# One cross-attention of a four-layer kernel, rebuilt as a pipeline with normalised heads, folded value weights and split float32 products

**Trace summary.** How to read it: one execution, slowest core, us unless ns; L and a number is a source line. 1 busy time by engine, 2 the same in 40 slices (tenths; PEclk the granted TensorE clock), 3 DMA queues, 4 the chain that set the end, 5 groups by cost and what they waited for, 6 DMA issues and landing times. The chain is left out here.

```text
span 2906.2 us, 46437 instructions
## 1 busy us (share of the span) xinstructions
PE 2450.2 (84%) x15998; PEld 1876.4 (65%) x15999; DVE 1614.9 (56%) x3750; ACT 1095.6 (38%) x1906; POOL 643.3 (22%) x558
## 2 busy tenths in 40 slices
PE   4999735799994999896999999996957987889998
PEld 3666423699993666685666666665845765766667
DVE  5666376666667444565555555554665665432227
ACT  2555322444441444322555555552213554212211
POOL 2000000222221000211333333332224441430014
PEclk7999566899997999998999999998977999799999
DMA  2000120200001000001000000000000000331112
GB/s 77 6 5 4 44 70 0 98 8 8 8 1 58 1 1 1 6 1 75 2 2 2 2 2 2 2 0 31 1 3 5 6 4 30 145 121 45 46 38 82
DMA packets 34960, 75.60 MB, mean 26 GB/s; under 512 B 8625, under 2 KB 28721, under 8 KB 31618
## 3 DMA queue, kind: packets, MB, share of 16 engines
q1 hardware_dynamic: 31746, 65.31, 6.2%
q0 software_dynamic: 3072, 8.39, 0.9%
HBM read 57.17 MB, written 16.52 MB: 25 GB/s over the span
## 5 line engine op out<-in xcount | busy, mean ns | idle before, releaser
L942 DVE TENSOR_REDUCE nmax<-PS 128x4 f32<-128x512 f32 (+1 forms) x320 | 168.9, 578 | 171.6 <-PE PS L690 165.5
L1468 POOL TENSOR_TENSOR STAT<-STAT,MHALF 128x4 f32<-128x4 f32 x128 | 128.8, 1007 | 273.5 <-DVE STAT L1642 272.7
L1054 ACT ACTIVATE pT<-PS 128x512 f32<-128x512 f32 x256 | 149.7, 600 | 101.8 <-PE PS L713 101.0
L1641 DVE TENSOR_REDUCE STAT<-QT 128x4 f32<-128x512 f32 x128 | 87.4, 683 | 128.3 <-ACT QT L1703 128.3
L374 PE MATMUL PS<-IDENT,xn 128*128 128x128 f32 x224 | 38.6, 354 | 130.8 <-DVE xn L321 71.5
L2551 PE MATMUL PS<-EXP_routed,XT_routed 128*128 x312 | 142.1, 599 | 2.3 <-DVE XT_routed L2628 2.3
L734 PE MATMUL PS<-pT,vs 128*32 128x128 f32 (+1 forms) x2048 | 130.8, 300 | 0.4 <-ACT avT L1064 0.4
L1523 PE MATMUL PS<-WREG,XS 128*128 128x512 f32 x256 | 123.5, 605 | 8.8 <-DVE QT L1650 8.8
L1951 ACT ACTIVATE H<-PS 128x512 f32<-128x512 f32 x64 | 38.2, 598 | 230.2 <-PE PS L1882 230.2
L563 POOL TENSOR_TENSOR hrstd<-hvar,MHALF 128x16 f32<-128x16 f32 x32 | 92.9, 2905 | 142.3 <-DVE hvar L906 142.3
L374 PEld LDWEIGHTS PS<-IDENT,xn 128*128 128x128 f32 x224 | 37.0, 191 | 132.7 <-DVE xn L321 72.4
(11 more groups left out here) (367 smaller groups left out, 6910.2 us busy)
## 6 DMA issues: line engine op xcount, KB each, us to landing
EXP_routed<-experts SPq DMA_DIRECT2D x8, 1536.0 KB, 11.7
WREG<-weights SPq DMA_DIRECT2D x4, 1536.0 KB, 8.9
rows_in<-ZERO SPq DMA_DIRECT2D x1, 4992.0 KB, 16.2
XG_routed<-rows_in SPq DMA_DIRECT2D x39, 128.0 KB, 2.1
rows_out<-Y_routed SPq DMA_DIRECT2D x39, 128.0 KB, 1.7
WREG<-weights SPq DMA_DIRECT2D x2, 2129.0 KB, 11.2
WREG<-weights SPq DMA_DIRECT2D x2, 2048.5 KB, 9.4
WREG<-weights SPq DMA_DIRECT2D x2, 1089.0 KB, 6.8
```

The lines of the kernel that those rows point to most:

```text
L942: ins = dve.tensor_reduce(dst, S[:, :, lo:hi], AX, ALU.max, negate=True)
L1054: act.activation(pT[:, u % PB, :], PS[2 + u % 2][:, :], ACT.Exp, scale=float(HD) ** -0.5).then_inc(p_exp.sem, 1)
L1468: pool.tensor_tensor(qrstd[:, m % 2, :], qvar[:, m % 2, :], MHALF[:, 0:4], ALU.pow).then_inc(rstd_out.sem, 1)
L1641: ch.link(dve.tensor_reduce(qsum[:, m % 2, :], SQ[:, m % 2, :].rearrange("p (h c) -> p h c", h=4), AX, ALU.add))
```

**Starting point.**

| | before |
|---|---|
| median of three runs | 2910.68 us |
| the profiled execution's own time | 2907.97 us |
| its span in the profile | 2906.2 us |
| TensorE busy (PE) | 2450.2 us, 84% |
| TensorE weight loads (PEld) | 1876.4 us, 65% |
| VectorE busy (DVE) | 1614.9 us, 56% |
| ScalarE busy (ACT) | 1095.6 us, 38% |
| GpSimd busy (POOL) | 643.3 us, 22% |
| third cross-attention: load of `Wo` issued, last output product begun | at 1362.9 us, at 1972.7 us |
| ScalarE square of one 128x512 item (L1703), mean | 595 ns |
| GpSimd 128x4 power (L1468) and 128x512 normalise (L1474), mean | 1007 ns and 1039 ns |

**Task.**

```python
def rmsnorm(x, g, eps=1e-5):
    return x * jax.lax.rsqrt(jnp.mean(jnp.square(x), axis=-1, keepdims=True) + eps) * g
# x is layer-normed first; heads are split off the last axis
q = rmsnorm((x   @ Wq).heads, gq)      # Wq 256 x 2048
k = rmsnorm((ctx @ Wk).heads, gk)      # Wk 128 x 2048
v = (ctx @ Wv).heads                   # Wv 128 x 2048
o = softmax(q @ k.T / sqrt(128)) @ v
x = x_before + tanh(gate) * (o.merged @ Wo)   # Wo 2048 x 256
```

**Change tried.**

`big_attention(4, 2, "rms")` is replaced by `normed_attention(4, 2)`. Its output weights are now loaded during the norm block ahead of it, and the weights of the feed-forward network after it during the attention. `Wv` comes transposed and is multiplied with `Wo` once, head by head (`NHI`, `NLO`); probabilities are then multiplied with the context itself. Query projection, key projection, probabilities times context, and the output product go in three passes over high and low float32r parts. Keys are normalised as before; the queries' squares are summed by matmuls with a column of ones, and their reciprocal root is put into the scale of the exponent, one activation for each head. The work is a pipeline of 8 steps a turn, across turns. The core of the diff:

```diff
-        def big_attention(s, tg, kind):
-...
+        def normed_attention(s, tg):
+            W, STEP = 2, 8
+            UNITS = 8
+            OFF = dict(x_high=-6, x_low=-5, ctx_high=-4, ctx_low=-3, queries=0, squares=0, keys=0, key_squares=0, key_sums=0,
+                       key_rstd=0, query_sums=1, query_var=1, query_rstd=1, scale_keys=1, turn_keys=2, keys_out=2, scores=3,
+                       subtract=3, exponent=3, sums=4, normalise=4, turn_probs=4, probs_high=4, probs_low=4, rows_high=-4, rows_low=-3, values=5, high=5, low=5,
+                       project_out=6, add=14)
+...
+            def earlier(eng, cnt, i, n, back):
+                if n >= back:
+                    eng.wait_ge(cnt.sem, cnt.at(i, n - back + 1))
+                elif not (isinstance(i, int) and i == 0):
+                    eng.wait_ge(cnt.sem, cnt.at(i - 1, STEP + n - back + 1))
+...
+                @block.gpsimd
+                def _(pool):
+                    for n in range(8):
+                        pool.wait_ge(wq_hi.sem, wq_hi.at(0, n + 1))
+                        pool.tensor_tensor(part_of(WQL, n), part_of(wq, n), part_of(WQH, n).bitcast(F32),
+                                           ALU.subtract).then_inc(wq_lo.sem, 1)
+...
+                    run(pool, dict(normalise=(normalise, STEP), query_rstd=(query_rstd, STEP), key_rstd=(key_rstd, STEP),
+                                   x_low=(x_low, 1), ctx_low=(ctx_low, 1), rows_low=(rows_low, 1)))
+                @block.tensor
+                def _(pe):
+...
+                    for n in range(UNITS):
+                        for j in range(2):
+                            h = 2 * n + j
+                            ins = pe.matmul(PS[n][:, j * DIM:(j + 1) * DIM], wvT[:, h * P:(h + 1) * P], WO[:, h, :], start=True, stop=True)
+                        ins.then_inc(v_ps.sem, 1)
+...
+                    def queries(i, u, r):
+...
+                        earlier(pe, sq_done, i, u, 1)
+                        for j in range(2):
+                            h = 2 * u + j
+                            dst = PS[5][:, j * WT:(j + 1) * WT]
+                            passes = [(m[:, k * 2048 + h * P:k * 2048 + (h + 1) * P], x[:, r, k, :])
+                                      for k in range(KD) for m, x in ((WQH, XHI), (WQH, XLO), (WQL, XHI))]
+                            for n, (m, x) in enumerate(passes):
+                                ins = pe.matmul(dst, m, x, start=(n == 0), stop=(n == len(passes) - 1))
+                        ins.then_inc(q_ps.sem, 1)
+                    def query_sums(i, u, r):
+                        pe.wait_ge(sq_done.sem, sq_done.at(i, u + 1))
+                        earlier(pe, rstd_in, i, u, 1)
+                        for n in range(4):
+                            j, b = divmod(n, 2)
+                            at = 4 * (u % 2) + n
+                            ins = pe.matmul(PS[1][:, at:at + 1], SQQ[:, u % 2, j * WT + b * TOK:j * WT + (b + 1) * TOK], ONES[:, 0:1],
+                                            start=True, stop=True)
+                        ins.then_inc(q_sums.sem, 1)
+                    def keys(i, t, r):
+...
+                        earlier(pe, k_scaled, i, t, 2)
+                        for n, (c, m) in enumerate(((CTH, WKH), (CTH, WKL), (CTL, WKH))):
+                            ins = pe.matmul(PS[6 + t % 2][:, :], c[:, r, b, :], part_of(m, part), start=(n == 0), stop=(n == 2))
+                        ins.then_inc(k_ps.sem, 1)
+                    def turn_keys(i, t, r):
+                        pe.wait_ge(k_scaled.sem, k_scaled.at(i, t + 1))
+                        earlier(pe, pT_sb, i, t, 3)
+                        for c in range(4):
+                            ins = pe.transpose(PS[2][:, c * P:(c + 1) * P], KN[:, t % 2, c * P:(c + 1) * P], IDENT[:, :])
+                        ins.then_inc(kT_ps.sem, 1)
+                    def scores(i, t, r):
+...
+                        earlier(pe, s_sub, i, t, 1)
+                        for c in range(4):
+                            ins = pe.matmul(PS[0][:, c * P:(c + 1) * P], QT[:, part % 2, c, b * TOK:(b + 1) * TOK],
+                                            KT[:, t % 4, c * P:(c + 1) * P], start=True, stop=True)
+                        ins.then_inc(s_ps.sem, 1)
+                    def turn_probs(i, t, r):
+                        pe.wait_ge(p_norm.sem, p_norm.at(i, t + 1))
+...
+                    def values(i, t, r):
+...
+                        earlier(pe, av_sb, i, t, 1)
+                        for n, (m, x) in enumerate(((CRH, PHI), (CRH, PLO), (CRL, PHI))):
+                            ins = pe.matmul(PS[3][:, :], m[:, r, t % 2, :], x[:, t % 2, :], start=(n == 0), stop=(n == 2))
+                        ins.then_inc(av_ps.sem, 1)
+                    def project_out(i, t, r):
+...
+                        for c in range(4):
+                            cols = slice(c * P, (c + 1) * P)
+                            for n, (u, m) in enumerate(((UHI, NHI), (UHI, NLO), (ULO, NHI))):
+                                ins = pe.matmul(dst, u[:, t % 2, cols], m[:, 4 * part + c, :], start=(t == c == n == 0),
+                                                stop=(t >= STEP - 2 and c == 3 and n == 2), skip_group_check=True)
+                        ins.then_inc(out_ps.sem, 1)
+                    run(pe, dict(scores=(scores, STEP), turn_keys=(turn_keys, STEP), values=(values, STEP), queries=(queries, STEP),
+                                 keys=(keys, STEP), turn_probs=(turn_probs, STEP), query_sums=(query_sums, STEP),
+                                 project_out=(project_out, STEP)))
+                @block.vector
+                def _(dve):
+...
+                    run(dve, dict(add=(add, 1), sums=(sums, STEP), subtract=(subtract, STEP), low=(low, STEP), scale_keys=(scale_keys, STEP),
+                                  query_var=(query_var, STEP), key_sums=(key_sums, STEP), probs_low=(probs_low, STEP)), start_of_period, end_of_period)
+                @block.scalar
+                def _(act):
+...
+                    def exponent(i, t, r):
+                        part, b = divmod(t, 2)
+                        act.wait_ge(s_sub.sem, s_sub.at(i, t + 1))
+                        act.wait_ge(rstd_out.sem, rstd_out.at(i, 2 * part + 2))
+                        for c in range(4):
+                            pr = PR[:, t % 2, c * P:(c + 1) * P]
+                            at = 2 * (c % 2) + b
+                            ins = act.activation(pr, pr, ACT.Exp, scale=qrstd[:, 2 * part + c // 2, at:at + 1])
+                        ins.then_inc(p_exp.sem, 1)
+...
+                    run(act, dict(keys_out=(keys_out, STEP), high=(high, STEP), exponent=(exponent, STEP), queries=(queries, STEP),
+                                  squares=(squares, STEP), key_squares=(key_squares, STEP), probs_high=(probs_high, STEP), rows_high=(rows_high, 1),
+                                  x_high=(x_high, 1), ctx_high=(ctx_high, 1)))
-            lambda: norm_block(5),
-            lambda: big_attention(4, 2, "rms"),
+            lambda: norm_block(None, loads=load_wo(1)),
+            lambda: normed_attention(4, 2),
```

More of the change, by code:

```diff
@@ L134, in build @@
         raw_loaded = [count("raw_loaded0"), count("raw_loaded1")]
-        q_ps, qT_sb = count("q_ps"), count("qT_sb")
+        q_ps, qT_sb, q_sums = count("q_ps"), count("qT_sb"), count("q_sums")
+        k_ps, k_sq, k_var, k_rstd, k_scaled, kT_ps, kT_sb = (count(n) for n in ("k_ps", "k_sq", "k_var", "k_rstd", "k_scaled", "kT_ps", "kT_sb"))
+        ctx_hi, ctx_lo, wk_hi, wk_lo, wq_hi, wq_lo = (count(n) for n in ("ctx_hi", "ctx_lo", "wk_hi", "wk_lo", "wq_hi", "wq_lo"))
         def plain(name):
@@ new lines, in normed_attention @@
+            begin(1, v_ps=UNITS, w_hi=UNITS, w_lo=UNITS, wk_hi=4, wk_lo=4, wq_hi=8, wq_lo=8)
+            begin(turns + 2, dve_step=STEPS)
+            FIRST, LAST = -1, turns - 1 + OFF["add"] // STEP
+            LOOP0, LOOPS = 2, (turns - 4) // 2
+            wq, wkeys, wvT = w(s, "wq"), w(s, "wk"), w(s, "wvT")
+            WO = WREG[1][:, 0:16 * DIM].rearrange("p (h n) -> p h n", h=16)
+            QT = wq[:, 0:2048].rearrange("p (a h t) -> p a h t", a=2, h=4)
+            KT = wq[:, 2048:4096].rearrange("p (a n) -> p a n", a=4)
@@ new lines, in normed_attention @@
+            KN, SQQ = (wkeys[:, lo:lo + 1024].rearrange("p (a n) -> p a n", a=2) for lo in (0, 1024))
+            SQK, PR = (wvT[:, lo:lo + 1024].rearrange("p (a n) -> p a n", a=2) for lo in (0, 1024))
+            spare = WIDTH[5]
+            CT, CR = (WREG[1][:, lo:lo + 2 * WT].rearrange("p (a b t) -> p a b t", a=2, b=W) for lo in (spare, spare + 512))
+            PHI, PLO = (tile(n, [P, 2, 512], F32R) for n in ("PHI", "PLO"))
+            CRH, CRL = (tile(n, [P, 2, W, CDIM], F32R) for n in ("CRH", "CRL"))
@@ L1423, in big_attention @@
+            WQH, WQL = (tile(n, [P, KD * 2048], F32R) for n in ("WQH", "WQL"))
```

(199 more changed lines are left out.)

268 lines of the change are left out of this document (78 added, 190 removed).

**Outcome.** The edit saved 4.6% of the run time.

The changed kernel takes 2787.28 us (median of four runs, 2771.88 to 2801.14) against 2918.59 us of the kernel before (four runs, 2909.98 to 2936.62): a ratio of 0.9541, 95% interval 0.9469 to 0.9613. It is 131 us faster by the medians, and 138 us by the fastest run of each.

A forecast was written before the change was run, and what follows sets the result against it. TensorE was taken to bound the third cross-attention: 64 steps, at most 461 us, plus 15 to 18 folding and 10 to 15 filling and draining, about 485 us, 125 less. Forecast 2785 us, range 2755 to 2830.

The forecast's parts named there:

- The bound: Third cross-attention: TensorE bounds it, busy 549 of 617 us; the stage costs about 612 us, all on the path.
- The step: New third cross-attention on TensorE: 5.40 us read from the folded attention, adjusted to 7.21 us, perhaps 6.8; 64 steps.
- The ends: Around the 64 steps of the new stage: 15 to 18 us to fold and split weights, 10 to 15 to fill and drain.
- The sum: Whole new stage: steps at most 461 us plus folding, splitting, filling and draining, about 485 us, 125 less.
- The other engines: New stage's steps: the other engines should just fit, VectorE 5.4 us a step, ScalarE about 5.
- The other side: New stage's hand-offs serialise: 9.6 us a step, 614 us of steps, about 2945 us in all; slower by over 1% 0.04.

**Why the prediction was right.**

The main cause of the measured gain is that TensorE, which sets the time of this stage, has less to do for each item and waits less in each turn. The stage and its norm block went from 629.0 to 491.0 us, 138.0 less; TensorE's work in the attention fell by 93 us (549.2 to 456.3 us busy) and its idle time by 45 (62 to 16.6). The time of an item on TensorE, read from the timelines, fell from 8.26 to 6.93 us: the value projection (0.86) is gone, the four products in three passes are 0.77 cheaper together, and the sums of query squares took back 0.37, as they cost 0.81 us where the query transposes cost 0.44. The idle time before stood for the most part where each turn passed from its keys to its queries and its chain of engines had to fill; at the change of turns itself it was 4.9 us in all.

Altered kernels bear both parts out. With turns made to wait for each other again, and all else of the new stage kept, stage and norm block took 576.1 us; with the three-pass products made as plain float32 again 545.6; with both 603.5. So in the new plan the overlap of turns is worth 58 to 85 us and the cheaper products 27 to 55, each the more the other is there. The remaining 25.5 us belong to what was not undone, the folded value weights, the sums in place of query transposes and the order of the steps, and no run splits them further. The loss of 85 us with turns made to wait has two parts: 51 us of idle time, close to the 45 that the change took away, and 34 us of longer busy time, in part at a lower granted clock (0.96 over the attention, where the kernel before had 0.99 and the changed one 0.99).

- **The bound.** The prediction said that TensorE bounds the stage and that all of it lies on the path. Right: in the steady part TensorE was busy for 393.1 of 395 us, and one extra product of about 0.85 us in each step made the step 0.84 us and the kernel about 50 us longer.
- **The step.** It was added up from the timeline of the second layer's attention, which has the same heads and runs as such a pipeline: at most 7.21 us, perhaps 6.8. It measured 6.93. The sums of squares were bounded by the scores' 0.99 and took 0.81; the scores took 0.89; the keys, priced like the values at 0.78, took 0.70; the transposes of probabilities took 0.44 in place of 0.36; the rest was as read.
- **The ends.** Folding and splitting were put at 15 to 18 us and took 13.8 (1377.6 to 1391.4). Filling and draining were put at 10 to 15 us; 472.9 - 13.8 - 64 x 6.93 leaves 15.6.
- **The sum.** The stage was forecast at about 485 us and 125 us shorter (its terms, 461, 15 to 18 and 10 to 15, add up to 486 to 494); it took 473 and was 138 shorter. Taking the step at its upper bound was the main excess: 64 x (7.21 - 6.93) is 18 us. That the predicted 2785 us met the measured 2787 so closely is partly luck: 13 us too little gain in the stage were offset, in the profiled execution, by the untouched first stage, which took 14.6 us more there.
- **The other engines.** VectorE was put at 5.4 us a step and ScalarE at about 5, so that they would just fit. Over the 395 us of the steady part, 57 steps of 6.93 us, they were busy for 286.8 and 261.3 us, about 5.0 and 4.6 a step.
- **The other side.** The feared case was a step stretched to 9.6 us because maximum, exponent, sum and transposes wait for one another through single banks (the buffers `PS` that the matmuls write). Only four of 63 steps were over 7.02 us, 8.62 at most. The waits on those banks came to about 6 us in the pipeline. They are real, though: with turns made to wait for each other they took 45 us (23.7 + 21.2). What hides them in the pipeline, by the reading of the two traces, is TensorE's work on other items in the same step; that was not tested apart.
- **What it left out.** It priced the new stage and not the reasons of the gain: it said nothing of how the 138 us divide into work (93) and waiting (45), nor that the kernel before had most of its 62 us of idle time inside the turns, where the queries begin.

**What to carry to other kernels.**

Where a stage with the same shape already runs in the kernel at a steady step, read that step from start to start in the timeline, add and take away the products that differ, and multiply; matmul durations of the profile are too long for this (0.28 us listed for a pass that costs 0.12). Then ask whether the engine that sets the step stays fed between turns: here the same products took 85 us more when each turn drained before the next began. Look for the idle time by its place in the turn: before the change, most of it stood where the queries began, and little at the change of turns. A cheaper product and a better overlap do not simply add: here going back to plain float32 products cost 54.6 us in a stage where TensorE hardly waits, and 27.4 us in one where it waits for 67.5. And price what replaces a removed operation: the sums of squares cost TensorE more than the transposes that they made needless.

**What was not expected of the hardware.**

- **Untouched stages differ from run to run.** The first stage, the same code in all six kernels, took 337.8 to 339.8 us in four profiles, 352.7 in the changed kernel's and 366.6 in the one with turns made to wait. Windows of that stretch, in the kernel before and then in the changed one:

```profile
110.00:260.00 150.00, 137.66 (x1558) 98.44 (x1558) 102.97 (x306) 84.53 (x160) 9.56 (x18) 1.00 0.02 5
```

```profile
110.00:260.00 150.00, 140.16 (x1403) 99.26 (x1401) 91.83 (x272) 76.54 (x144) 8.52 (x16) 0.88 0.02 5
```

The granted clock is 1.00 in one and 0.88 in the other, and 1403 matmul instructions get through where 1558 did. The last attention, also the same code, took 322.6 to 323.4 us in four profiles and 336.2 and 337.9 in the two kernels whose turns wait, where its granted clock was 0.80 in place of 0.84 to 0.86; whether those two edits cause it is open. The kernel before alone ranges from 2900.99 to 2936.67 us over 13 runs. The steady part of the changed attention showed none of this; its clock was 1.00.

- **A one-column float32 product is not cheap.** The four sums of squares took 0.81 us a step, nearly as much as four score products of 128 columns (0.89). Their result has one column each; the weights that they load are as large, and loading kept TensorE's weight path busy for 0.97 us for the sums and 0.98 for the scores. That the loading sets the price was not tested.
